# Loads and stores of an attention pass in quarters of a strip instead of whole strips, in an 8-core fp32 kernel

## The chip, the cores and the metric

The kernel runs on the 8 cores of one Trainium2 chip, one program on each core. Cores 0 to 3 lie on one die and cores 4 to 7 on the other. The time of a run is the device time of the slowest core, in microseconds (us); a core's span runs from its first to its last instruction. Each image (4 of 512 x 512 x 64, fp32) is shared by two cores: core 2i and core 2i+1 take image i, each computes the attention for the whole image, and each writes its own half of the output.

## The reference

Two layers, each added to its input. The first is window attention (windows of 8 x 8 tokens, 4 heads of 16), the second a spectral convolution with 32 x 17 modes; both work on a group-normalised input.

```
def _L0_conv_ref(vid, modulator, w_qkv, b_qkv, w_proj, b_proj):
    x = windows of 8 x 8 tokens of vid            # (t * nh * nw, 64, c)
    x = x + modulator[None]
    qkv = jnp.einsum('bnc,dc->bnd', x, w_qkv) + b_qkv
    q, k, v = jnp.split(qkv, 3, axis=-1)          # 4 heads of 16
    attn = jnp.einsum('bhnd,bhmd->bhnm', q * scale, k)
    attn = jax.nn.softmax(attn, axis=-1)
    out = jnp.einsum('bhnm,bhmd->bhnd', attn, v)
    out = jnp.einsum('bnc,dc->bnd', out, w_proj) + b_proj

def _L1_conv_ref(x, W_real, W_imag):
    spec = rfftn(x over h, w); xs = the 32 x 17 low modes of spec
    conv_modes = jnp.einsum('bimn,mnio->bomn', xs, W_real + 1j * W_imag)
    y = irfftn(conv_modes put back, all other modes 0)

x = x + _L0_conv_ref(_gn(x), ...)
x = x + _L1_conv_ref(_gn(x), ...)
```

## The kernel before

An image is cut into 64 strips of 8 rows (`S` = 64). One strip is 1 MB: 128 partitions with 2048 floats (`ROW`), 8 KB in a row. The program has four passes, each a block of its own that all engines enter and leave together.

Pass 1 reads all strips once for the statistics of the first normalisation. Pass 2, which the change is about, does the attention of all 64 strips, adds it to the input, stores the result of the second half of the strips in DRAM (`x1`), and does the forward transform of the second layer along a row (`y1`). Pass 3 mixes the modes, and pass 4 does the inverse transform and writes the output.

In pass 2 every strip comes in twice: once transposed, `x_t`, into the ring `shared` of 3 strips (`XT`), and once as rows, `x`, into the ring `xs` of 4 strips (`RING`). The work is written out by hand as a software pipeline. A step s of the loop has 8 ticks (`NC`), and in a tick each engine does one eighth of several strips:

- GpSimd (POOL) adds the modulator to strip s of `shared`, one quarter at each even tick (L889, `xt_sum`); it waits there for the whole strip's load (L887, `xt_loaded`). In the same queue it makes the masked keys (L854, `kh_ok`) that TensorE's scores need.
- TensorE (PE) does, for strip s - 1, the projections (L547, L559), the scores (L576), the transposes (L592) and the values (L609, L618), and the output projection (L648) of strips s - 2 and s - 3. The counter `qk_ps` rises by one with each tick's L547.
- VectorE (DVE) takes the maxima (L781, L785), normalises (L799) and adds the residual in `xs` (L817, `x1_ok`). Strip s - 3 is ended in ticks 0 to 4 of step s; its first three rows were done in ticks 5 to 7 of the step before.
- ScalarE (ACT) moves q and k out of PSUM (L730, `qk_ok`), does the exponentials (L692) and the squares of strip s - 3 (L740, `sq_ok`, one quarter at each odd tick), and POOL folds the same quarter (L868, `fold_ok`).

SyncE (SP) issues all DMAs in the order of its own program (`body`, from L478), and waits with the queue standing still. In step s it sends, in this order: the load of strip s + 1 of `x_t` once the projections of strip s - 2 are done (L472); for 28 of the strips the store of strip s - 3 of `x1`, once its 8 rows are ended (L507); the load of strip s + 1 of `x` into the slot of strip s - 3, once its squares and folds are done and its store has landed (L476); and four small stores of `y1` (L524). Two weight loads of 2176 KB (`early_w`, L494) stand in steps 4 and 6.

At its end each engine passes `join`: one wait for the last sum, one for each of the 4 `stored` semaphores and one for each of the 2 `y_stored`.

## Time and profile before

| | |
|---|---|
| three runs | 2889.07, 2901.08 and 3112.35 us, median 2901.08 us |
| profiled execution | 2895.22 us; the slowest core's span in it 2893.4 us |
| spans of the cores | 2865.5 to 2893.4 us |
| busy share of the span | PE 95%, ACT 71%, DVE 70%, PEld 67%, POOL 54% |
| moved in the span | 330.44 MB, 114 GB/s on average |
| pass 1 | about the first 216 us |
| pass 2 | from there to about 2632 us |
| passes 3 and 4 | the rest, some 260 us |

One execution of the program was recorded on every core. The page and the answers shown here are of the slowest, core 5, where nothing else is said. PE is TensorE's matmuls and PEld its weight loads, which run beside them. "issue" is idle time in which the engine waited for nothing that the profile shows, and SPq is SyncE's own queue. The 1.8 us between the span and the execution's time lie outside the first and last instruction.

### The profile page before, as it was taken

To read this page: it belongs to the slowest core of one execution; us is meant where nothing else is said; L and a number is where in the kernel's file an instruction comes from. 1 tells how busy PE (TensorE), PEld (TensorE's weight loads), DVE (VectorE), ACT (ScalarE), POOL (GpSimd) and SP (SyncE) were. 2 spreads that over 40 slices of the span, in tenths; PEclk is the share of its full clock that TensorE was granted. 3 is DMA by queue.
4 is the path that set the end of the run, shared out by engine and by line. 5 is a ranking of instruction groups with operands and counts; after the bars stand their busy time and mean duration, and the time that the engine had idled before them with its cause. 6 is when DMAs were issued, how large, how long until landed. Compare 5 with 4: busy or idle time off the path is not lost. (4 is left out here: it accounts for less than half of the span.)

```text
span 2893.4 us, 137318 instructions; the slowest of 8 cores (2865.5 to 2893.4 us)
## 1 busy us (share of the span) xinstructions
PE 2742.8 (95%) x57838; PEld 1938.2 (67%) x57838; DVE 2016.1 (70%) x3383; ACT 2068.3 (71%) x5095; POOL 1557.1 (54%) x2058
## 2 busy tenths in 40 slices
PE   8888999999999999999999999999999999997994
PEld 1116777777777777777777777777777777776742
DVE  8995777767677777777777777777777777771263
ACT  5656787778778788888888877888887887871110
POOL 0004666666666666666666666666666666652000
PEclk9998999999999999999999999999999999996555
DMA  9993221121111111111122222222222222215699
GB/s 314 338 313 101 84 89 64 63 63 63 63 63 63 64 54 59 62 57 59 61 78 92 92 88 82 92 93 93 93 93 92 93 92 92 78 51 192 224 324 337
DMA packets 68405, 330.44 MB, mean 114 GB/s; under 512 B 26132, under 2 KB 27028, under 8 KB 31448
## 3 DMA queue, kind: packets, MB, share of 16 engines
q1 hardware_dynamic: 67800, 321.66, 32.5%
q8 instruction: 467, 7.65, 1.1%
q14 instruction: 138, 1.13, 0.1%
HBM read 254.26 MB, written 67.37 MB: 111 GB/s over the span
## 5 line engine op out<-in xcount | busy, mean ns | idle before, releaser
L781 DVE TENSOR_REDUCE peak<-score_banks 128x8 f32<-128x512 f32 x1024 | 702.7, 686 | 601.8 <-PE score_banks L576 601.8
L854 POOL TENSOR_SCALAR k_heads<-qk_sb,b_q,head_mask 128x256 f32<-128x256 f32 x1024 | 557.8, 554 | 607.7 <-ACT qk_sb L730 607.4
L785 DVE TENSOR_TENSOR shifted<-score_banks,peak 128x512 f32<-128x512 f32 x1024 | 708.0, 691 | 35.1
L730 ACT ACTIVATE qk_sb<-qk_banks,b_q 128x512 f32<-128x512 f32 x512 | 354.6, 693 | 415.7 <-PE qk_banks L547 412.9
L592 PE MATMUL score_banks<-ident,shifted 128*128 128x128 f32 x4096 | 560.9, 280 | 11.1 <-issue 6.4
L718 ACT ACTIVATE v_diag<-v_bank 64x128 f32<-64x128 f32 x2048 | 553.2, 270 | 18.0
L692 ACT ACTIVATE probs<-score_banks 128x512 f32<-128x512 f32 x1024 | 552.4, 596 | 12.1 <-PE score_banks L592 11.8
L592 PEld LDWEIGHTS score_banks<-ident,shifted 128*128 128x128 f32 x4096 | 439.1, 140 | 102.1 <-DVE shifted L785 70.3
L880 POOL TENSOR_TENSOR sum_sq<-sum_sq,sq 128x512 f32<-128x512 f32 x256 | 326.2, 1274 | 247.2 <-ACT sq L740 247.2
L889 POOL TENSOR_TENSOR shared<-shared,mod_cur 128x512 f32<-128x512 f32 x256 | 324.9, 1270 | 194.9 <-DVE w_qk L831 194.9
L576 PEld LDWEIGHTS score_banks<-k_heads,qk_sb 32*64 32x64 f32 x16384 | 241.7, 131 | 233.5 <-issue 222.3
L576 PE MATMUL score_banks<-k_heads,qk_sb 32*64 32x128 f32 x16384 | 366.1, 281 | 13.4 <-issue 5.9
L648 PE MATMUL qk_banks<-w_out,heads 128*128 128x128 f32 x2048 | 367.0, 302 | 8.9 <-DVE xs L817 6.3
L868 POOL TENSOR_TENSOR folded<-xs 128x256 f32<-128x256 f32 x512 | 361.6, 727 | 4.7 <-DVE xs L817 4.7
L547 PE MATMUL qk_banks<-shared,w_qk 64*64 64x128 f32 x8192 | 347.0, 283 | 6.2 <-issue 6.2
L609 PE MATMUL value_bank<-probs,v_diag 128*32 128x64 f32 x16384 | 341.2, 222 | 12.1 <-issue 10.3
L648 PEld LDWEIGHTS qk_banks<-w_out,heads 128*128 128x128 f32 x2048 | 268.9, 191 | 97.7 <-issue 93.5
L559 PE MATMUL v_bank<-w_v,shared 128*128 128x128 f32 x2048 | 315.9, 277 | 9.0 <-ACT v_diag L718 5.1
L609 PEld LDWEIGHTS value_bank<-probs,v_diag 128*32 128x32 f32 x16384 | 255.1, 109 | 102.3 <-issue 101.1
L618 PE MATMUL value_bank<-probs,ones_diag 128*32 128x256 f32 x4096 | 320.2, 380 | 1.2 <-issue 1.0
L559 PEld LDWEIGHTS v_bank<-w_v,shared 128*128 128x128 f32 x2048 | 271.8, 193 | 13.0 <-issue 9.3
L547 PEld LDWEIGHTS qk_banks<-shared,w_qk 64*64 64x64 f32 x8192 | 221.0, 133 | 70.0 <-issue 8.4
(127 smaller groups left out, 2305.0 us busy)
## 6 DMA issues: line engine op xcount, KB each, us to landing
p_x<-in_x SPq DMA_DIRECT2D x64, 1024.0 KB, 7.6
shared<-in_x_t SPq DMA_DIRECT2D x64, 1024.0 KB, 5.6
xs<-in_x SPq DMA_DIRECT2D x64, 1024.0 KB, 5.6
x<-xs SPq DMA_DIRECT2D x28, 1024.0 KB, 5.6
room<-in_w_mix SPq DMA_DIRECT2D x6, 2176.0 KB, 17.2
shared<-x SPq DMA_DIRECT2D x8, 1024.0 KB, 21.1
early_w<-x SPq DMA_DIRECT2D x8, 1024.0 KB, 17.1
room<-x SPq DMA_DIRECT2D x8, 1024.0 KB, 17.0
```

The lines of the kernel that those rows point to most:

```text
L547: last = nc.tensor.matmul(qk_banks[to:to + 64, o:o + P], w_qk[rows, i, 64 * ab:64 * ab + 64], tok[rows, odd::2, :], start=True, stop=True)
L559: last = nc.tensor.matmul(v_bank[:, (2 + q) * P:(3 + q) * P], tok, w_v[:], start=True, stop=True)
L576: last = nc.tensor.matmul(score_banks[to:to + 64, o:o + P], qk_sb[rows, t % 4, odd, 0, twin, :], k_heads[rows, t % 4, odd, twin].rearrange ...
L592: last = nc.tensor.transpose(score_banks[:, o:o + P], shifted[:, t % 2, u, g, twin].rearrange("p h n -> p (h n)"), ident[:])
L609: nc.tensor.matmul(value_bank[o:o + 32, pair * N:pair * N + N], v_diag[:, t % NC, 2 * pair + g, ab].rearrange("p h k -> p (h k)"), probs[: ...
L648: last = nc.tensor.matmul(qk_banks[:, 512 * i + 3 * P:512 * i + 4 * P], tok, w_out[:], start=True, stop=True)
L692: nc.scalar.activation(probs[:, t % 2, u].rearrange("p w g a n -> p (w g a n)"), score_banks[:, 512 * u:512 * u + 512], ACT.Exp)\
L718: last = nc.scalar.activation(dst[:, :, odd, :, h, :], src[:, :, h], ACT.Copy)
L781: nc.vector.tensor_reduce(peak[:, t % 2, half], rows, axis=AX.X, op=ALU.max).then_inc(peak_ok, 1)
L785: nc.vector.tensor_tensor(shifted[:, t % 2, half].rearrange("p g w h n -> p g (w h) n"), rows, peak[:, t % 2, half].unsqueeze(3).to_broadc ...
L854: last = nc.gpsimd.tensor_scalar(k_heads[:, c % 4, :, :, h, :], qk_sb[:, c % 4, :, 1], b_q[:, 1:2], head_mask[:, h:h + 1], ALU.add, ALU.mult)
L868: last = nc.gpsimd.tensor_tensor(folded[:, eo, rows].rearrange("p r i c -> p (r i) c"), side(0), side(1), op)
```

## The change

Every transfer of a whole strip in pass 2 becomes four transfers of a quarter: 256 KB, 128 pieces of 2 KB instead of 128 pieces of 8 KB. In step s SP goes through the quarters g = 0 to 3 and sends for each the quarter of `x_t`, of `x1` (where there is one) and of `x`, with waits of their own:

- `x_t` of strip s + 1, quarter g, waits until the projections of strip s - 1 have done 2g ticks (for g = 0 this is the wait of before);
- `x1` of strip s - 3, quarter g, waits for 2g + 2 of its 8 rows;
- `x` of strip s + 1, quarter g, waits for the folds and squares of g + 1 quarters of strip s - 3, and for that quarter's store to have landed.

The readers of the rings (L817 on DVE, L889 on POOL) still wait for all four quarters of a strip. The semaphores `stored` become 16 instead of 4, and so `join` has 19 waits on each engine instead of 7. The two loads of `x_t` at the end of pass 1 are cut in the same way. The bytes and the work of the other engines stay as they were.

```diff
             for s in range(2):
-                sp.dma_start(x_transposed(shared, s), ext["x_t"][image(s, S)]).then_inc(xt_loaded[s], 16)
+                for g in range(4):
+                    part = slice(WP * N // 4 * g, WP * N // 4 * (g + 1))
+                    sp.dma_start(x_transposed(shared, s)[:, part], ext["x_t"][image(s, S)][:, part]).then_inc(xt_loaded[s], 16)
...
-        stored = [sem(f"stored{i}") for i in range(RING)]
+        stored = [[sem(f"stored{i}_{g}") for g in range(NG)] for i in range(RING)]
...
             for i in range(RING):
-                wait_apart(eng, stored[i], 16 * ((S // 2 - RING) // RING), joined)
+                for g in range(NG):
+                    wait_apart(eng, stored[i][g], 16 * ((S // 2 - RING) // RING), joined)
...
-                if live(s, 1) and s:
-
-                    wait_item(sp, qk_ps, s, -2, NC, NC)
-                    load_xt(s + 1)
...
-                if live(s, -3) and S // 2 <= s - 3 < S - RING:
-
-                    wait_item(sp, x1_ok, s, -3, PS, PS)
-                    slot = (s - 3) % RING
-                    sp.dma_start(x1[s - 3 - S // 2], xs[:, slot].rearrange("p r i a c -> p (r i a c)")).then_inc(stored[slot], 16)
-                if live(s, 1):
-                    slot = (s + 1) % RING
-                    if s >= RING - 1:
-
-                        wait_item(sp, fold_ok, s, -3, NG, NG)
-                        wait_item(sp, sq_ok, s, -3, NG, NG)
-                        if s - 3 >= S // 2:
-                            sp.wait_ge(stored[slot], ((s - 3 - S // 2) // RING + 1) * 16)
-                    load_xs(s + 1)
+                for g in range(NG):
+                    if live(s, 1) and s:
+
+                        wait_item(sp, qk_ps, s, -1, NC, 2 * g)
+                        load_xt(s + 1, g)
+                    if live(s, -3) and S // 2 <= s - 3 < S - RING:
+
+                        wait_item(sp, x1_ok, s, -3, PS, 2 * g + 2)
+                        store_x1(s - 3, g)
+                    if live(s, 1):
+                        if s >= RING - 1:
+
+                            wait_item(sp, fold_ok, s, -3, NG, g + 1)
+                            wait_item(sp, sq_ok, s, -3, NG, g + 1)
+                            if s - 3 >= S // 2:
+                                sp.wait_ge(stored[(s + 1) % RING][g], ((s - 3 - S // 2) // RING + 1) * 16)
+                        load_xs(s + 1, g)
...
-                    dve.wait_ge(loaded[slot], ((s + off) // RING + 1) * 16)
+                    dve.wait_ge(loaded[slot], ((s + off) // RING + 1) * 16 * NG)
...
-                pool.wait_ge(xt_loaded[slot], (s // XT + 1) * 16)
+                pool.wait_ge(xt_loaded[slot], (s // XT + 1) * 16 * NG)
```

The engines of computation keep their order. What moves is SP's queue. In the second half of pass 2, before, one step of it reads so (the load of `x_t`, the store of `x1`, the load of `x`, the stores of `y1`):

```order
L472 DMA shared<-in_x_t 128x2048 [waits qk_ps]
L507 DMA x1<-xs 128x2048 [waits x1_ok]
L476 DMA xs<-in_x 128x2048 [waits stored2,sq_ok,fold_ok]
L524 DMA y1<-width_modes 18x4x64 [waits y_ok]
L524 DMA y1<-width_modes 18x4x64
L524 DMA y1<-width_modes 16x4x64 x2
```

The same place now, the end of one step and the first two quarters of the next (`stored0_1` is the semaphore of quarter 1 of slot 0):

```order
L481 DMA xs<-in_x 128x512 [waits stored3_3,sq_ok,fold_ok]
L534 DMA y1<-width_modes 18x4x64 [waits y_ok]
L534 DMA y1<-width_modes 18x4x64
L534 DMA y1<-width_modes 16x4x64 x2
L476 DMA shared<-in_x_t 128x512 [waits qk_ps]
L486 DMA x1<-xs 128x512 [waits x1_ok]
L481 DMA xs<-in_x 128x512 [waits stored0_0,sq_ok,fold_ok]
L476 DMA shared<-in_x_t 128x512 [waits qk_ps]
L486 DMA x1<-xs 128x512 [waits x1_ok]
L481 DMA xs<-in_x 128x512 [waits stored0_1,sq_ok,fold_ok]
```

A group of three small transfers now stands four times in a step where one group of three large ones stood, and each group has its own waits; the next quarter of `x_t` stands behind the wait for the store of the quarter before it.

## Rows read from the trace of the kernel before

**Rows 1.** The page: head, busy times, DMA share in 40 slices.

```profile
span 2893.4 us, 137318 instructions; the slowest of 8 cores (2865.5 to 2893.4 us)
PE 2742.8 (95%) x57838; PEld 1938.2 (67%) x57838; DVE 2016.1 (70%) x3383; ACT 2068.3 (71%) x5095; POOL 1557.1 (54%) x2058
DMA  9993221121111111111122222222222222215699
```

**Rows 2.** Busy times by stretch: us, engines, clock, DMA share, GB/s.

```profile
326.25:364.42 38.17, 36.59 (x865) 27.38 (x866) 26.87 (x49) 29.93 (x78) 24.23 (x32) 1.00 0.34 119
401.33:440.99 39.66, 36.59 (x865) 27.37 (x866) 28.24 (x51) 29.81 (x78) 24.21 (x32) 1.00 0.33 114
744.01:783.69 39.68, 37.79 (x865) 28.51 (x866) 26.96 (x49) 29.92 (x78) 24.23 (x32) 0.96 0.19 62
1820.48:1856.66 36.18, 36.07 (x865) 27.26 (x866) 26.87 (x49) 29.81 (x78) 24.25 (x32) 1.00 0.26 92
289.11:2482.10 2192.99, 2153.86 (x50977) 1620.73 (x50978) 1586.62 (x2835) 1759.42 (x4602) 1430.02 (x1888) 1.00 0.23 77
2523.75:2559.93 36.18, 36.07 (x865) 27.25 (x865) 26.86 (x49) 29.82 (x78) 22.97 (x32) 1.00 0.02 5
```

**Rows 3.** SP in order of time, one step of pass 2.

```profile
434.09 0.33 SPq L476 DMA_DIRECT2D xs<-in_x  x1
435.83 1.68 SPq L524 DMA_DIRECT2D y<-width_modes  x4
440.99 0.35 SPq L472 DMA_DIRECT2D shared<-in_x_t  x1
```

**Rows 4.** PE in order of time, same place; idle time in brackets.

```profile
438.64 0.45 PE L547 MATMUL qk_banks<-shared,w_qk 64*64 64x128 f32 x8
440.48 0.45 PE L547 MATMUL qk_banks<-shared,w_qk 64*64 64x128 f32 x8 [1.39 <-issue]
```

**Rows 5.** DMA queues from 434.1 to 438.1: packets, MB, share.

```profile
q1 hardware_dynamic: 125, 1.02, 75.6%
```

**Rows 6.** DMA queues from 438.1 to 440.5.

```profile
DMA packets 342, 0.11 MB, mean 46 GB/s; under 512 B 338, under 2 KB 338, under 8 KB 338
q8 instruction: 1, 0.02, 2.4%
```

**Rows 7.** DMA queues from 1856.66 to 1892.84, one strip.

```profile
q8 instruction: 7, 0.11, 1.3%
```

**Rows 8.** The page: DMA queues, and a load's time to landing.

```profile
q8 instruction: 467, 7.65, 1.1%
shared<-in_x_t SPq DMA_DIRECT2D x64, 1024.0 KB, 5.6
```

**Rows 9.** Source line L472: time to landing, over all its loads.

```profile
DMA to landing us min/median/max: 4.8/5.6/12.5
```

**Rows 10.** SP of core 3: L472 in steps 3 and 62.

```profile
290.72 0.33 SPq L472 DMA_DIRECT2D shared<-in_x_t  x1
2473.59 0.35 SPq L472 DMA_DIRECT2D shared<-in_x_t  x1
```

**Rows 11.** Spans and granted clock of the cores.

```profile
core 3: 2886.6 us, clock 0.955
core 5: 2893.4 us, clock 0.953
```

**Rows 12.** ACT, then POOL, in order of time.

```profile
1036.03 0.69 ACT L730 ACTIVATE qk_sb<-qk_banks,b_q 128x512 f32<-128x512 f32 x1 [0.83 <-PE qk_banks L547]
...
1047.38 1.27 POOL L889 TENSOR_TENSOR shared<-shared,mod_cur 128x512 f32<-128x512 f32 x1
```

**Rows 13.** SP in order of time, a step with a store.

```profile
1513.16 0.34 SPq L507 DMA_DIRECT2D x<-xs  x1
1519.82 0.33 SPq L476 DMA_DIRECT2D xs<-in_x  x1
```

**Rows 14.** DVE, then SP, at the end of pass 2.

```profile
2631.43 0.16 DVE L842 COPY sqsum<-v_bank 128x1 f32<-128x1 f32 x1 [4.98 <-PE v_bank L677]
...
2632.97 0.34 SPq L961 DMA_DIRECT2D shared<-y  x1
```

More of the change, by code:

```diff
@@ L470, in _, with load_xt, load_xs, store_x1 @@
         def _(sp):
-            def load_xt(strip):
-                sp.dma_start(x_transposed(shared, strip), ext["x_t"][image(strip, S)]).then_inc(xt_loaded[strip % XT], 16)
-            def load_xs(strip):
-                slot = strip % RING
-                sp.dma_start(xs[:, slot].rearrange("p r i a c -> p (r i a c)"), ext["x"][image(strip, S)]).then_inc(loaded[slot], 16)
+            def load_xt(strip, g):
+                part = slice(WG * N * g, WG * N * (g + 1))
+                sp.dma_start(x_transposed(shared, strip)[:, part], ext["x_t"][image(strip, S)][:, part])\
+                    .then_inc(xt_loaded[strip % XT], 16)
+            def load_xs(strip, g):
+                slot, rows = strip % RING, slice(2 * g, 2 * g + 2)
+                sp.dma_start(xs[:, slot, rows].rearrange("p r i a c -> p (r i a c)"),
+                             ext["x"][image(strip, S)][:, ROW // NG * g:ROW // NG * (g + 1)]).then_inc(loaded[slot], 16)
+            def store_x1(strip, g):
+                slot, rows = strip % RING, slice(2 * g, 2 * g + 2)
+                sp.dma_start(x1[strip - S // 2][:, ROW // NG * g:ROW // NG * (g + 1)],
+                             xs[:, slot, rows].rearrange("p r i a c -> p (r i a c)")).then_inc(stored[slot][g], 16)
             def body(s):
-                if live(s, 1) and s:
-                    wait_item(sp, qk_ps, s, -2, NC, NC)
-                    load_xt(s + 1)
                 if s == 2:
@@ L526, in body @@
                                 .then_inc(y_stored[slot], 16)
-            load_xs(0)
+            for g in range(NG):
+                load_xs(0, g)
             for s in range(S + 3):
```

## The prediction

> **What bounds the kernel now.** I read the page first, for who is busy, then the busy times by stretch, strip by strip, then the timelines of SP, PE and the DMA queues at a slow place. The page puts PE at 95% of the span, every other engine at 71% or less, and shows that the DMA engines are nearly idle through pass 2, a tenth or two of their time, while they are full in passes 1 and 4 [rows 1]. So bandwidth cannot be what pass 2 lacks; either PE's own work or something that makes PE wait is.
>
> The strips tell which. SP issues L472 once per strip, just when PE has ended the projections of a strip, so its times are the clock of the pipeline. The fastest strips take 36.18 us with PE busy for 36.07 us: PE is the bound there and nothing is to be had but fewer matmuls. A stretch near the end, in which no strip is loaded or stored (DMA share 0.02), takes the same 36.18 us on the same 865 matmuls [rows 2]. That is the floor. From step 3 to step 62 core 5 needs 2192.99 us for 59 strips, 37.17 us each, so 59 x (37.17 - 36.18) = 58.4 us are lost above the floor. The slow strips are not slow evenly: one takes 39.66 us, another 39.68 us, others nothing extra, on the same count of instructions [rows 2].
>
> Where do they lose it? In the strip that ends at 440.99, PE stops in the middle of a group of 16 equal matmuls for 1.39 us, and the profile finds nobody that it waited for ("issue") [rows 4]. All its data are there, since it had used the same tiles a moment before. At 434.09 SP had issued a whole-strip load [rows 3]. From 434.1 to 438.1 the DMA engines moved 125 of its 128 pieces and nothing else; the one packet of the instruction queue came only after 438.1 [rows 5, 6]. Instructions are themselves brought in by DMA: 467 packets with 7.65 MB, 16 KB each, over the span [rows 8], 7 of them in a strip [rows 7], so one every 36.18 / 7 = 5.2 us. My reading: a block that is asked for early in a 1 MB transfer is held back until that transfer is nearly through, PE runs dry, and stops. The hold here is about 438.1 - 434.1 = 4.0 us, and 1.39 us of it became a stall, so PE has about 2.6 us in hand. This is an estimate from one place. It also explains the uneven strips: the 7 blocks and the transfers both recur with the strip, so they meet in the same way for several strips on end and then drift apart.
>
> **The change, part by part.** *Quarters in place of strips.* A quarter has a fourth of the packets. If the hold goes with the length of one transfer it becomes 4.0 / 4 = 1.0 us, and even two sent back to back (`x_t` and `x` of the same quarter) hold for 2.0 us, below the 2.6 us in hand. The four groups of a step are two ticks apart, 9 us, so no third one joins them; in the 28 strips with a store, the load of `x` waits for the landing of that quarter's store, which separates it from the two before. The excess of the ordinary strips then goes. Bounds: all 58.4 us of core 5, or none. I take nearly all, because the floor was reached in a strip without transfers and in strips with them, so nothing but the meeting of block and transfer is needed to explain the excess.
>
> *What does not go.* The two 2176 KB weight loads of steps 4 and 6 are not cut. Their strips took 38.17 and 39.66 us [rows 2], 38.17 + 39.66 - 2 x 36.18 = 5.5 us above the floor; I keep all of it (bounds 0 and 5.5 us, since part comes from the strip load beside them). For unlucky meetings elsewhere I leave 3 us, an estimate from nothing but the small distance between 2.0 and 2.6 us; its bounds are 0 and half of what was to be gained, 26 us. The rest of core 5's excess is 58.4 - 5.5 = 52.9 us, and the gain 49.9 us.
>
> *The clock.* One strip shows a granted clock of 0.96, one of the two slowest [rows 2]; 4% under full over 39.68 us is 3.2 us at 1.2 instead of 2.4 GHz, which costs 1.6 us. It is part of the excess already counted, and if it comes from PE's stall there it goes with it; if not, those 1.6 us stay.
>
> *The new waits on SP.* The quarters g = 1 to 3 of `x_t` are now paced by `qk_ps`; before, the whole strip was asked for at the step's start. Quarter 3 is sent after tick 5's projections, which L730 marks at 1036.03, and POOL's L889 of the next step needs it at 1047.38 [rows 12]: 11.3 us for a transfer of 256 KB, when 1 MB lands in 5.6 us as the median and 12.5 us at the worst [rows 8, 9]. So this wait is covered by 5.7 us or more. If it were not, POOL's masked keys (L854) would queue behind L889 and PE's scores behind them. Also queued behind each wait of SP are the next quarters and the `y1` stores, which nobody reads in this pass. The wait for a store's landing was about 1519.82 - 1513.16 = 6.7 us, at the head of the `x` load [rows 13]; now it stands four times, each for at most as long, within a group's 9 us. Strips of `x` are used two steps later, so nothing there is near the path.
>
> *More issues.* SP pays 0.35 us for one [rows 3], and 12 more loads and stores in 36 us are no burden to a queue that mostly waits. Smaller pieces may cost the DMA engines time; with a share of 0.26 in the fullest strips [rows 2] even twice the cost leaves half of them free. I put both at nothing.
>
> *The join.* From DVE's last copy (its end 2631.59) to SP's first issue of pass 3 at 2632.97 all engines pass 7 waits and the block's end in 1.38 us [rows 14]. Twelve more waits in parallel on five engines cost between 0 and 12 / 7 x 1.38 = 2.4 us; I take 1 us.
>
> *The sum.* Core 5: 2893.4 - 52.9 + 3 + 1 = 2844.5 us. But the slowest core counts, and the excess differs between them. Core 3 went from 290.72 to 2473.59, 2182.87 us for the 59 strips, 48.2 us over the floor [rows 10]; it can give up 48.2 - 5.5 = 42.7 us, so 2886.6 - 42.7 + 3 + 1 = 2847.9 us [rows 11]. Core 3 becomes the slowest. With the 1.8 us outside the span that is 2849.7, so **2850 us**. It stands against this execution's 2895.2 us (-1.6%) and the median of the runs shown, 2901.1 us (-1.8%). A measurement of this kernel can tell about 2% from no change, so a change that works as I think is at the edge of it.
>
> **A rule beside the rows.** The Trainium skill, "Runtime: NRT & Kernel Launch", section Instruction fetch mechanics, says that engines refill in 16 KiB blocks by a DMA queue of their own and that crossing a block is "mostly hidden". By the rule there would be no stall to remove and the time would stay at 2895 us. The row of 1.39 us disagrees in the strips where block and transfer meet; in the floor strips the trace agrees.
>
> **The rivals.**
>
> *Nothing to shorten (2895 us).* The instruction block may be late for another reason than the length of one transfer: if the DMA engines already take turns between queues, piece by piece, a block never waits for more than a piece, and cutting transfers changes nothing. The stalls would then come from somewhere else and stay. Against it speaks that no instruction packet at all ran in 4.0 us of a 5.2 us cadence while 125 data packets did [rows 5, 7]. For it, that the profile doesn't show when the block was asked for. The Trainium skill, "DMA: Bandwidth & Descriptors", section Queues, rings and completion order, states such turns at the granularity of a packet, which may be several descriptors; by the one-descriptor reading this rival holds, by a packet of a whole engine's share the forecast does. The trace shows the long hold.
>
> *Groups act as one (2870 us).* If what holds the block is the whole backlog in the queue, not one transfer, a group of three quarters holds for up to 3.0 us, over the 2.6 us in hand, and the small `y1` stores, which were still running after the load [rows 6], add to it. If half of the 52.9 us stays, core 5 ends at 2893.4 - 26.4 + 1 + 1.8 = 2870 us, others near it.
>
> *The number counts, not the length (slower, 3070 us).* If each transfer holds a block for about as long as a whole one did, because the hold is start and completion and not data, the places of collision grow from 2 or 3 a strip to 8 or 12. The excess of 58.4 us would be fourfold, 2895.2 + 3 x 58.4 = 3070 us. It decides once a quarter's hold passes the 2.6 us in hand. Against it: the hold ends as the last pieces go out, so it follows data.
>
> **How the numbers follow.** The forecast has 0.80: its own range is 2836 to 2862 us (all gone, weight loads too, on core 3: 2886.6 - 48.2 + 1.8 = 2840 us, and a few us for the opening of the pass, where four strips were asked for at once and now two and a half are; above, 12 us of unlucky meetings). Groups as one has 0.11, nothing to shorten 0.05, slower 0.04. The range of 2836 to 2880 us takes in the forecast and most of the second. Two per cent below 2901 is 2843 us, below 2895 it is 2837 us: a quarter of the forecast's weight lies there. Faster by over 2% 0.20, within 2% 0.76, slower 0.04.
>
> **What would show it.** In the profile of the changed kernel nearly every strip should take 36.2 to 36.3 us, as 1820.48 to 1856.66 does, except the two with weight loads; "issue" stalls of PE over 1 us inside a group of matmuls should be gone; the instruction queue should show 7 packets a strip and no hole of 4 us; the loads of a quarter should land in 2 to 3 us (an estimate between the issue and a whole strip's 5.6 us); POOL's L889 should never wait for a DMA. If strips still reach 38 us at places where only quarters are in flight, the theory of the length is wrong. If the strips are all at the floor and the end is still above 2860 us, passes 3 and 4 have taken it back, for instance because cores that arrive together share the memory's bandwidth there.

## The result, and the profile after it

| | before | after |
|---|---|---|
| median of 13 runs each | 2899.75 us | 2889.33 us |
| the same without the slower executions (2 and 3) | 2899.47 us | 2888.23 us |
| profiled execution | 2895.22 us | 2881.33 us |
| span, slowest core | 2893.4 us (core 5) | 2879.6 us (core 2) |

In the slower executions one die or both ran at a lower granted clock and the time was some per cent longer: ratios and, from here on, medians are of the others, and e5 below has times but no profile of an execution of that kind.

The ratio is 0.9961 [0.9947, 0.9974]: the change makes the kernel faster by 0.4%, some 11 us, where 50 us were forecast, and the time lies above the range. The page of the changed kernel (head, busy times, DMA share in 40 slices; the instruction queue; three kinds of transfer with count, size and median time to landing) stands against [rows 1, 8]:

```profile
span 2879.6 us, 138026 instructions; the slowest of 8 cores (2869.8 to 2879.6 us)
PE 2741.9 (95%) x57838; PEld 1948.0 (68%) x57838; DVE 2015.3 (70%) x3383; ACT 2063.7 (72%) x5095; POOL 1556.8 (54%) x2058
DMA  9993222222222222222223333333333233215699
...
q8 instruction: 467, 7.65, 1.1%
...
shared<-in_x_t SPq DMA_DIRECT2D x256, 256.0 KB, 3.2
xs<-in_x SPq DMA_DIRECT2D x256, 256.0 KB, 3.0
x<-xs SPq DMA_DIRECT2D x112, 256.0 KB, 4.5
```

The engines' busy times and the 467 packets of instructions are as before. A fourth of the bytes lands in 3.2 us where the whole took 5.6 us: far more than a fourth of the time. The store (`x<-xs`), sent right behind a load, takes 4.5 us; a whole one took 5.6 us.

Where the time went shows when pass 2 is cut in two: steps 3 to 34, 32 strips in which nothing is stored, and steps 35 to 61, 27 strips with a store. At the floor of 36.18 us they take 1157.8 and 976.9 us. Busy times by stretch, core 5 of before:

```profile
289.11:1488.69 1199.58, 1171.08 (x27649) 880.03 (x27650) 860.08 (x1537) 954.61 (x2497) 775.70 (x1024) 1.00 0.20 65
1488.69:2482.14 993.45, 982.82 (x23329) 740.74 (x23329) 726.58 (x1299) 804.81 (x2107) 654.32 (x864) 1.00 0.26 91
```

The same of after, core 2, and then two single strips of it, the one that begins with the weight load of step 4 and a later one:

```profile
290.28:1465.15 1174.87, 1162.91 (x27649) 875.94 (x27649) 859.69 (x1537) 951.85 (x2496) 775.92 (x1024) 1.00 0.21 66
1465.15:2468.34 1003.19, 986.65 (x23329) 742.02 (x23329) 724.90 (x1297) 803.57 (x2107) 654.31 (x864) 1.00 0.31 90
326.57:368.80 42.23, 38.91 (x865) 29.03 (x866) 26.94 (x49) 29.85 (x79) 24.23 (x32) 0.92 0.33 107
442.56:478.73 36.17, 36.07 (x865) 27.25 (x865) 26.73 (x48) 29.73 (x78) 24.24 (x32) 1.00 0.20 64
```

In the first half the time above the floor falls from 1199.58 - 1157.8 = 41.8 to 17.1 us. In the second it rises from 16.6 to 26.3 us. Over all eight cores the means are 37.9 to 14.2 and 13.0 to 28.6 us. So the change does in the first half about what it was to do, and gives more than half of that back where the stores are.

**A stall with one quarter in flight.** SP, then PE, then the DMA queues in the stretch from the load's issue to the block, core 2 of after (start, duration, engine, line; idle time in brackets):

```profile
1150.88 0.33 SPq L476 DMA_DIRECT2D shared<-in_x_t  x1
```

```profile
1154.50 0.43 PE L558 MATMUL qk_banks<-shared,w_qk 64*64 64x128 f32 x3
1155.64 0.66 PE L558 MATMUL qk_banks<-shared,w_qk 64*64 64x128 f32 x13 [0.71 <-issue]
```

```profile
q1 hardware_dynamic: 144, 0.26, 33.0%
```

The 144 packets are the quarter and nothing else, and none of the instruction queue ran in the 2.50 us from 1150.88 to 1153.38. The next stretch, 1153.38 to 1155.7, begins with it:

```profile
DMA packets 2, 0.02 MB, mean 11 GB/s; under 512 B 0, under 2 KB 0, under 8 KB 0
q8 instruction: 1, 0.02, 2.6%
```

It is the picture of [rows 4 to 6] with a quarter in the place of a strip: hold, block, and PE going on 2.3 us after the block. The quarter moved in 144 packets of which 128 are its pieces: as many pieces as the whole strip had, each a fourth as long.

**A stall with a load and a store in flight.** SP and PE of the same core in the second half:

```profile
1955.37 0.33 SPq L476 DMA_DIRECT2D shared<-in_x_t  x1
1955.74 0.43 SPq L486 DMA_DIRECT2D x<-xs  x1
```

```profile
1959.58 0.42 PE L644 MATMUL qk_banks<-folded,fwd_w 128*32 128x128 f32 x7
1960.66 0.52 PE L644 MATMUL qk_banks<-folded,fwd_w 128*32 128x128 f32 x9 [0.66 <-issue]
```

The queues from 1955.3 to 1958.4, and then to 1960.7:

```profile
q1 hardware_dynamic: 266, 0.49, 54.1%
...
shared<-in_x_t SPq DMA_DIRECT2D x1, 256.0 KB, 3.5
x<-xs SPq DMA_DIRECT2D x1, 256.0 KB, 5.1
```

```profile
q1 hardware_dynamic: 22, 0.03, 5.7%
q8 instruction: 1, 0.02, 2.6%
```

The block comes at 1958.43, 3.06 us after the first issue, when 266 of the packets of the two transfers are through.

**Which instruction stalls.** I counted PE's instructions (matmuls, weight loads and waits) through the whole trace: 1788 in a strip, some 119,700 in all, 256 to each of the 467 packets. Then every stall of over 0.3 us inside steps 3 to 62, on all eight cores:

| kernel | stalls a core | sum, us a core | place in the 256 |
|---|---|---|---|
| before | 27.9 | 24.1 | 187, in 223 of 223 |
| after | 27.1 | 20.8 | 187, in 217 of 217 |

All stand at the same place of the 256, and their median end is 2.37 us after a block's packet began. Where nothing had been sent for 6.5 us, that packet of before begins at instruction 7 in the median, and nine in ten begin between 46 instructions ahead of the border and 52 behind it (50 instructions are 1 us). The plainest reading is that a block is asked for near a border of 256 (the request itself is in no view), can be used 2.35 us after its packet begins, and is needed 187 instructions after the border, which is 3.8 us. PE then has 3.8 - 2.35 = 1.45 us in hand, give or take that spread of 1 us, not 2.6. And since 1788 = 7 x 256 - 4, the borders move by only 4 instructions from strip to strip: a transfer that stands at a bad place stands there for many strips on end.

From the first issue to the block's packet, in medians over the blocks that were held (for the four quarters at once, those whose border lies some 2 us behind the issue; at 3.5 us behind it the packet comes after 5.0 us):

| in flight | us |
|---|---|
| whole strip, 1 MB | 4.2 to 4.7 |
| quarter load | 2.3 to 2.5 |
| quarter load and quarter store | 3.2 |
| four quarters at once (e3) | 3.4 to 3.6 |
| quarter store alone (e11) | 1.75 |
| weight load, 2176 KB | 6 to 9 |

### The profile page after: what moved, and what is told of

Same layout as the page of the kernel before. It is cut to its first block and busy times, and to the rows that moved or that the text cites. A ratio compares the mean times of both kernels' runs of the same rounds, so it can differ in the third digit from the quotient of the medians.

```text
span 2879.6 us, 138026 instructions; the slowest of 8 cores (2869.8 to 2879.6 us)
## 1 busy us (share of the span) xinstructions
PE 2741.9 (95%) x57838; PEld 1948.0 (68%) x57838; DVE 2015.3 (70%) x3383; ACT 2063.7 (72%) x5095; POOL 1556.8 (54%) x2058
## 5 line engine op out<-in xcount | busy, mean ns | idle before, releaser
L900 POOL TENSOR_TENSOR shared<-shared,mod_cur 128x512 f32<-128x512 f32 x256 | 325.3, 1271 | 197.6 <-DVE w_qk L842 197.6
L570 PEld LDWEIGHTS v_bank<-w_v,shared 128*128 128x128 f32 x2048 | 271.8, 193 | 12.2 <-issue 9.4
## 6 DMA issues: line engine op xcount, KB each, us to landing
room<-in_w_mix SPq DMA_DIRECT2D x6, 2176.0 KB, 17.1
```

The lines of the kernel that those rows point to most:

```text
L570: last = nc.tensor.matmul(v_bank[:, (2 + q) * P:(3 + q) * P], tok, w_v[:], start=True, stop=True)
```

## The experiments

"First" and "second" are the time above the floor in the two halves, the mean of eight cores of the profiled execution. The kernel before ran beside each group, with medians of 2894.4 us (e1 to e4), 2898.2 (e5 to e8) and 2895.8 (e9 to e12).

| kernel | first | second | median us | ratio |
|---|---|---|---|---|
| before | 37.9 | 13.0 | 2899.47 | |
| after | 14.2 | 28.6 | 2888.23 | 0.9961 [0.9947, 0.9974] |
| e1_few_loads | 4.8 | 1.5 | 2843.90 | 0.9836 [0.9812, 0.9861] |
| e2_store_whole | 13.9 | 17.6 | 2872.01 | 0.9931 [0.9906, 0.9955] |
| e3_at_once | 15.2 | 21.1 | 2882.05 | 0.9957 [0.9942, 0.9972] |
| e4_aligned | 6.5 | 6.5 | 2852.01 | 0.9862 [0.9842, 0.9883] |
| e5_misaligned | – | – | 2877.50 | 0.9927 [0.9902, 0.9951] |
| e6_shift | 13.2 | 28.0 | 2902.58 | 1.0019 [0.9994, 1.0044] |
| e7_aligned2 | 2.6 | 4.6 | 2847.44 | 0.9815 [0.9773, 0.9857] |
| e8_halves_aligned | 5.9 | 4.2 | 2853.37 | 0.9833 [0.9791, 0.9875] |
| e9_shift_before | 27.3 | 41.7 | 2921.92 | 1.0089 [1.0061, 1.0117] |
| e10_worst | 31.4 | 40.0 | 2917.99 | 1.0075 [1.0046, 1.0105] |
| e11_apart | 14.4 | 12.2 | 2871.02 | 0.9908 [0.9884, 0.9933] |
| e12_by_partition | 28.6 | 35.9 | 2917.88 | 1.0067 [1.0028, 1.0105] |

### Number or data: e1

```diff
-                part = slice(WG * N * g, WG * N * (g + 1))
+                part = slice(WG * N * g, WG * N * g + (WG * N if strip < XT else FEW))
```

and the same for the load of `x`; `FEW` is 32, a sixteenth of the part.

> The changed kernel, but from the fourth (x_t: third) strip on each quarter load of the attention pass brings only 32 of its 512 floats per partition; number, order and waits of the transfers stay, the stores stay whole quarters, and the output is not the reference's. Theory A (TensorE stalls when a 16 KB instruction block is asked for while a transfer is in flight, and a transfer's hold is a fixed part of about 1.7 us from its issue plus its data, 0.8 us for a quarter): the hold of a load falls from 2.5 to about 1.8 us, close to what TensorE has in hand (1.45 us), so the strips of the first half, which have only loads, are all at 36.2 to 36.3 us, and the strips with stores keep most of their excess, since a store's hold stays; about 2880 us. Theory B (only the number of transfers counts): all strips as in the changed kernel, 2889 us, and its 1.1 us stalls in strips 24 to 32 remain. Theory C (something else than transfers makes TensorE late): no change, 2889 us.

Measured: 2843.90 us. The two halves on core 7:

```profile
289.26:1453.72 1164.46, 1157.52 (x27649) 873.99 (x27649) 859.75 (x1537) 955.58 (x2496) 775.10 (x1024) 1.00 0.06 13
1453.72:2431.66 977.94, 974.63 (x23329) 736.27 (x23330) 725.41 (x1297) 806.18 (x2106) 653.96 (x864) 1.00 0.13 38
```

The loads of one of its strips, 443 to 480 us (count, size, median to landing):

```profile
xs<-in_x SPq DMA_DIRECT2D x4, 16.0 KB, 1.7
shared<-in_x_t SPq DMA_DIRECT2D x4, 16.0 KB, 1.7
```

With twelve sends a strip, all waits of the change and four quarter stores, the second half is 1.0 us above its floor of 976.9 on this core, 1.5 in the mean. So neither the number nor the waits nor the stores by themselves cost more than that; the data of the loads is needed for the loss. What is left is in the first half, where the weight loads are. PE stalls 2.4 times a core. The expectation of 2880 us missed: it had the stores keep the second half slow, and it had a load's hold fall to 1.8 us, where the blocks whose border lies 0.5 to 1.5 us behind the issue of such a load of `x_t` come 1.3 us behind the issue, in the median.

### Stores and loads together: e2, e11

e2 leaves the loads in quarters and sends the store whole, after three quarters of `x_t`; the four quarters of `x` follow its landing. e11 adds one wait to the changed kernel, so that a store goes out a tick behind its load:

```diff
                     if live(s, -3) and S // 2 <= s - 3 < S - RING:
+                        wait_item(sp, qk_ps, s, -1, NC, 2 * g + 1)
                         wait_item(sp, x1_ok, s, -3, PS, 2 * g + 2)
                         store_x1(s - 3, g)
```

> The changed kernel with the stores of x1 whole again (one transfer of 1 MB once the strip is ended; in those 28 steps the four quarter loads of x follow it together at the step's end, in the others they stay as changed). Theory A: a 256 KB store holds a block nearly as long as a 1 MB one (issue to block 3.2 us with its load beside it), so four of them per strip were what brought the loss of the second half; with one per strip the second half falls from about 30 us of excess per core to 10 to 16, the first half stays at about 12, the time is about 2873 us. Rival (the stores are not the cause): 2889 us.

> The changed kernel with the store (and the load of x behind it) of each quarter one tick behind the load of x_t, so that a store and a load of x_t are never in flight together. Theory A: 256 KB alone hold a block for about 2.4 us, a load and a store together for 3.2 us; with the pairs gone the second half falls from about 30 us of excess per core to 10 to 15: about 2872 us. Rival (it is the number of transfers, 12 a strip): the same as the changed kernel or slower, since a strip then has 12 separate sends, 2889 us.

Measured: the second half falls from 28.6 to 17.6 us in e2 and to 12.2 us in e11, with the first half unmoved (13.9 and 14.4). The halves of e11 on core 7:

```profile
291.02:1466.25 1175.23, 1162.04 (x27649) 875.30 (x27649) 860.29 (x1537) 954.38 (x2496) 775.29 (x1024) 1.00 0.22 66
1466.25:2457.41 991.16, 982.05 (x23329) 739.77 (x23330) 725.70 (x1297) 805.07 (x2107) 654.20 (x864) 1.00 0.30 91
```

Its transfers in the strip from 1955 to 1991 us (count, size, median to landing), and then those of after, core 2, in the same stretch:

```profile
shared<-in_x_t SPq DMA_DIRECT2D x4, 256.0 KB, 3.2
x<-xs SPq DMA_DIRECT2D x4, 256.0 KB, 2.5
```

```profile
x<-xs SPq DMA_DIRECT2D x4, 256.0 KB, 5.0
xs<-in_x SPq DMA_DIRECT2D x4, 256.0 KB, 3.5
```

The store lands in 2.5 instead of 5.0 us, on the same twelve sends in a strip. It is the pair that costs, about 16 us of the second half. That a load and a store of 256 KB hold a block for 3.2 us and each alone for 2.4 and 1.75 agrees with it.

### Cut, or spread: e3, e12

e3 cuts every transfer in four and sends the four at once, with the waits and at the places of before; e12 does the same with other quarters, 32 partitions of 8 KB instead of 128 of 2 KB:

```diff
-                part = slice(WG * N * g, WG * N * (g + 1))
-                sp.dma_start(x_transposed(shared, strip)[:, part], ext["x_t"][image(strip, S)][:, part])
+                part = slice(P // NG * g, P // NG * (g + 1))
+                sp.dma_start(x_transposed(shared, strip)[part], ext["x_t"][image(strip, S)][part])
```

> The changed kernel's quarters, 2 KB pieces and all, but sent with the waits of the kernel before: four quarters of one kind back to back. Theory A1 (a block waits for the whole backlog on the DMA engines): as the kernel before, 2895 to 2905 us, block packets 4 to 5 us after the first issue. Theory A2 (a block waits only for the transfer that is being served): blocks slip in after 2 to 2.5 us, excess about 15 to 25 us per core, 2865 us. If the pieces of 2 KB themselves cost, it is over 2905 us.

> Quarters sent together with the waits of the kernel before, as in the kernel that had quarters of 2 KB pieces at once (2882 us), but a quarter is now 32 partitions with whole pieces of 8 KB. Theory A2 (a block slips in between two transfers): four transfers instead of one are what helps, so again about 2882 us. Rival (the small pieces are what lets a block in earlier, since the engines take turns by a number of pieces): as the kernel before, 2897 us.

Measured: e3 15.2 and 21.1 us, 2882.05 us. Spreading the quarters over the strip, the larger part of the change, brings nothing over cutting them; in the first half the two are alike, and in the second, where spreading sets a store behind each load, it costs 7.5 us. e12 is slower than before. e3's time lies between the two that were expected for it (2865 and 2895 to 2905 us), e12's above both of its own (2882 and 2897 us). The pages, e3's and then e12's:

```profile
shared<-in_x_t SPq DMA_DIRECT2D x256, 256.0 KB, 4.0
```

```profile
shared<-in_x_t SPq DMA_DIRECT2D x256, 256.0 KB, 5.1
```

So four transfers in the place of one don't let the block in by being four. Small pieces, or the spread over all partitions, do. The two differ in both, and in e12 the loads are slower too and PE goes on 2.7 us behind a block's packet where it is 2.4 elsewhere, so which of them it is stays open.

### Place: e4, e10, e5, e7, e8

e4, e10 and e5 keep the order of SP and the size of before and only make each of the three sends of a step wait for a point of PE's program. A table gives, for each signal that PE raises in a step, its instruction; the send waits for the first signal that is `PHASE` or more behind a border of 256, and no two sends share a block:

```diff
+            def wait_point(s, off):
+                if s < 4 or s > 62:
+                    return
+                at = max(PE_AT20 + PE_STEP * (s - 20) + off, BLOCK * (last[0] + 1) + PHASE)
+                last[0], name, count = pe_point(at, PHASE)
+                if name:
+                    sp.wait_ge(points[name], count)
...
+                    wait_point(s, -212)
                     load_xt(s + 1)
```

(993 ahead of the store, 1324 ahead of the load of `x`.) e4 has PHASE 0, e5 190, e10 150. e7 has -20, the weight loads in four parts each and the `y1` stores at a point too; e8 is e7 with halves of a strip.

> The kernel before, whole transfers of 1 MB with 8 KB pieces, but each of the three transfers of a step also waits for a counted point of TensorE's program that lies just behind a border of 256 TensorE instructions (16 KB), where the next block has just been asked for; TensorE's own program is untouched. Theory A: no block is asked for early in a transfer, so strips 5 to 60 take 36.2 to 36.4 us whatever the transfers' size, and the excess falls from 59 to about 10 us: 2845 to 2855 us. Rival (it is the traffic itself, or its spreading, that slows TensorE): 2900 us as before.

> The same as the aligned kernel (whole 1 MB transfers, each waiting for a counted point of TensorE's program), but the points lie 190 or more instructions behind a border of 256, so just ahead of the next block's request. Theory A: most transfers now go out about 0.6 us before a block is asked for and hold it for some 4 us, of which TensorE has 1.45 us in hand: about 2.4 us lost by two in three of 150 transfers, 240 us over the aligned kernel's 2852, so 3050 to 3130 us. Rival (what helped was only that transfers were spaced by added waits): about 2852 us, since number, size and spacing are the same.

> The aligned kernel with its points 150 or more instructions behind a border. In the trace of the kernel before, the loads issued 144 to 215 instructions behind a border went with a stall of 0.7 to 1.2 us each, those issued 0 to 130 behind one with 0.1 to 0.3 us, and in the kernel with points at 190 and more the sends fell mostly outside that stretch. Theory A: about 150 transfers with 0.8 us more each, 120 us over the aligned kernel: 2940 to 2990 us. Rival (added waits and their spacing made the aligned kernel fast): about 2852 us.

> The aligned kernel with three refinements: the points lie 20 instructions ahead of the border instead of at it, the y1 stores get a point of their own, and the two 2176 KB weight loads of steps 4 and 6 go in four parts at points. Theory A: the 5 us of steps 3 to 6 and part of the 5 to 15 us left in other strips go: 2843 to 2850 us against 2852. If the y1 stores or the weight loads don't hold blocks, no difference.

> As the refined aligned kernel, but every strip transfer in two halves of 512 KB, each at its own border, so six of the seven blocks of a strip have one transfer behind them. Theory A: a half holds for about 3.1 us, which ends well before the next request even if it goes out 2 us late, so no strip loses anything: 2840 to 2846 us. If the fixed part of a transfer is what matters, twice the transfers make it worse than whole ones, above 2852 us.

Measured: e4 2852.01, e10 2917.99 us, from the same number of transfers of the same size with the same kind of wait: 66 us for the place alone, 58 of them in the strips (71.4 against 13.0 us), which is as much as core 5 had to give in all. e10's worst place, SP and then PE of core 2, and the queues from 448.6 to 453.8 and then to 456.4:

```profile
448.62 0.35 SPq L509 DMA_DIRECT2D shared<-in_x_t  x1
```

```profile
456.35 0.32 PE L649 MATMUL value_bank<-probs,v_diag 128*32 128x64 f32 x8 [1.95 <-issue]
```

```profile
q1 hardware_dynamic: 140, 1.05, 57.8%
...
shared<-in_x_t SPq DMA_DIRECT2D x1, 1024.0 KB, 5.7
```

```profile
q8 instruction: 1, 0.02, 2.6%
```

The block's packet comes 5.2 us after the issue, behind the whole MB, and 3.8 us after the block's border, which PE passes at 449.99. In e4 (core 7) the same load goes out at 445.73, with the block's packet right behind it, from 445.73 to 446.2, before the first of the data:

```profile
445.73 0.35 SPq L509 DMA_DIRECT2D shared<-in_x_t  x1
```

```profile
q8 instruction: 1, 0.02, 14.5%
q14 instruction: 1, 0.01, 6.8%
```

and PE does not stall there. e10 has 37.5 stalls a core with 42.4 us, e4 7.5 with 5.6 us; all 360 of them stand at instruction 187. e7 is the fastest of the kernels that load all their data, 2847.44 us or 1.85% under before [0.9773, 0.9857]. Its halves on core 2:

```profile
291.59:1453.10 1161.51, 1156.64 (x27649) 873.63 (x27649) 859.51 (x1537) 951.44 (x2496) 776.01 (x1024) 1.00 0.20 66
1453.10:2435.15 982.05, 977.94 (x23329) 737.79 (x23330) 725.39 (x1297) 802.72 (x2107) 654.67 (x864) 1.00 0.26 92
```

e8, with twice as many transfers of half the size, took 2851.2 to 2853.6 us where e7 took 2846.6 to 2849.4, and its expectation was 2840 to 2846: once the place is right, cutting brings nothing more and seems to cost a little.

e5 missed widely: 2878 us where over 3050 was expected. I had taken 190 for the worst place. With points up to 81 instructions apart, most of its sends fall at 190 to 255, and many of them so late that the next block has been asked for before the data moves. In the profiles of before, e4 and e10 together, a load of `x_t` issued at 144 to 191 is followed by 0.7 to 0.9 us of stalls, one at 192 to 223 by 0.4 to 0.5, and one issued later by 0.2 or less. The first of these stretches lies ahead of e5's points; e10 covers it, and even e10 came out below its 2940.

### Phase: e6, e9

Both put 128 waits that are met at once ahead of pass 1's first matmul, which moves all later work by half a block:

```diff
             pe.wait_ge(avg_loaded, 16)
+            for _ in range(128):
+                wait_apart(pe, set_up, 1, passed)
```

> The changed kernel with 128 waits that are already fulfilled put ahead of TensorE's first matmul of pass 1, half a block of 256 instructions. TensorE executes 1788 instructions in a strip, 4 short of 7 blocks, so the borders move by 4 instructions from strip to strip and by 256 in 64 strips. Theory A: the slow strips move by 32: what strips 3 to 23 had (near nothing) is now found in the second half and the loss of strips 24 to 63 in the first, weaker there for want of stores; total excess per core about 15 to 35 us instead of 42, 2865 to 2885 us. Rival (the slow strips are slow because of stores, or because of what the other cores do at that time): the pattern stays where it was, 2889 us.

> The kernel before, whole transfers and its own waits, with 128 fulfilled waits (half a block of instructions) ahead of TensorE's first matmul; they cost some 13 us at the start of pass 1, as the same waits did in the changed kernel. In the kernel before both loads of a step go out at the same place of a block (instruction 1536 = 6 x 256 apart), and that place moves by 4 instructions a strip, so the slow strips are about 5 to 22. Theory A: the shift of 128 moves them by 32 strips, to 37 to 54, and strips 8 to 31 come down to the excess that strips 32 to 55 had (about 5 us per 8 strips and less), whatever else is sent there; the time is about 2912 us, of which 13 are the waits. Rival (the early strips are slow for another reason, such as what the other cores do): the pattern stays, with about 15 us of excess in strips 8 to 15.

Measured: e6 (on the changed kernel) 13.2 and 28.0 us, as without it, and 2902.58 us where 2865 to 2885 was expected: the slow strips did not move. The time added is the waits themselves. PE's first matmul, in e6 and then in after, on core 2:

```profile
22.30 1.87 PE L258 MATMUL p_row_ps<-p_zero,ones 128*1 128x512 f32 x2 [22.30 <-issue]
```

```profile
3.00 1.87 PE L256 MATMUL p_row_ps<-p_zero,ones 128*1 128x512 f32 x2 [3.00 <-DMA group_avg<-in_group_avg]
```

It starts 19.3 us later, and step 3 starts some 14 us later in the mean, since pass 1 has slack. The run could not tell the theories apart: the four groups of after stand at 41, 85, 167 and 215 behind a border, and 128 further on at 169, 213, 39 and 87, which is nearly the same set. e9 (on the kernel before, with two or three sends a strip) does tell: its slow strips move. Its halves on core 3, against the 1157.8 and 976.9 us of the floor:

```profile
305.69:1491.02 1185.33, 1167.07 (x27649) 879.84 (x27650) 860.13 (x1537) 953.64 (x2496) 776.01 (x1024) 1.00 0.20 66
1491.02:2513.44 1022.42, 990.65 (x23329) 744.12 (x23329) 725.91 (x1297) 804.90 (x2107) 654.80 (x864) 0.99 0.25 88
```

By groups of steps, in us over the floor, the mean of the cores (a step here runs from its first matmul of the projections to the next step's, and the halves come out within 1 us of the table above):

| steps | 3 to 7 | 8 to 15 | 16 to 23 | 24 to 31 | 32 to 39 | 40 to 47 | 48 to 55 | 56 to 61 |
|---|---|---|---|---|---|---|---|---|
| before | 11.4 | 10.7 | 8.7 | 5.4 | 4.2 | 3.1 | 1.8 | 4.8 |
| e9 | 11.9 | 4.5 | 1.8 | 6.0 | 14.7 | 15.4 | 9.7 | 5.1 |

The hump that began at step 3 now begins at step 35, 32 strips or 32 x 4 = 128 instructions later (the 11.9 at the start holds the weight loads), and the small one of before at steps 59 to 62 now stands at 27 to 30. The time of 2922 us is above the 2912 that was expected. So the 13.0 us of before in the second half were luck of its phase: half a block on, the same strips lose 41.7 us. The changed kernel, whose sends stand all round the block, loses some 42 us at either phase, the kernel before 50.9 at one and 69.0 at the other.

## Why the prediction was wrong

**What bounds the kernel.** Right: the floor of 36.18 us, the time above it, and what takes it. All 223 stalls of over 0.3 us stand where a late block is missed, and e1, without most of the data, and e7, with all of it but at other places, nearly reach the floor.

**The step that failed is the hold and PE's time in hand:** "If the hold goes with the length of one transfer it becomes 4.0 / 4 = 1.0 us, and even two sent back to back (`x_t` and `x` of the same quarter) hold for 2.0 us, below the 2.6 us in hand." A quarter holds for 2.3 to 2.5 us, a load with a store for 3.2 us, and PE has 1.45 us. The hold does not go with the bytes, for two reasons. The 4.0 us of [rows 5] run from the issue, and the first packet of a load of `x_t` starts only 0.94 to 0.98 us after it, at every size (medians over the first half, in before, after and e1). And "A quarter has a fourth of the packets" is false: it has the same 128 pieces. Their last one ends 4.6 us after the issue for the 1 MB of before, 2.6 us for 256 KB and 1.3 us for the 16 KB of e1. So the data take 3.6 us for the whole and 1.7 us for a fourth of it, nearly half. The time in hand came from the same place: the 2.6 us were 4.0 - 1.39, as if the block had been asked for at the issue. It had not: the stall of [rows 4] begins at 439.09, its border was 3.8 us earlier, at 435.3, and the packet came at 438.1, so the block was 2.8 us late for a stall of 1.39 us. By one place alone, hold and lateness cannot be told apart; with them 1.0 against 2.6 us looked safe, when 2.4 against 1.45 us is not.

**"I take nearly all"** of the excess to go, a gain of 49.9 us. What went was 13.8 us from the slowest span, and in the mean of the cores 50.9 - 42.8 = 8.1 us. The first half gave 23.7 us and the second took 15.6 us. The reason given, that strips with transfers had reached the floor, is no reason: they had reached it by their place behind the border.

**The groups of three.** The separation of load and store was wrongly read. The store's landing keeps the load of `x` from the two before it, but `x_t` and `x1` are sent 0.37 us apart. By e11 this pair costs 28.6 - 12.2 = 16.4 us. The rival "groups act as one" had this mechanism, and its 2870 us lies within 20 us of the result; it was given 0.11. Its size was wrong as well, because the single quarters, which were to cost nothing, also stall.

**Weight loads.** Kept at 5.5 us. On core 2 the strips of steps 4 and 6 took 42.23 and 37.59 us, together 7.5 us over. Right in kind.

**Its own signs** were met. It wrote that the theory of the length is wrong "if strips still reach 38 us at places where only quarters are in flight". Of 456 strips without a weight load on the eight cores, 28 take over 38 us, all in the second half, where the quarters go in pairs (before: 30, of which 28 in the first half). PE's stalls of over 1 us were to be gone and went from 67 to 49, and a quarter lands in 3.0 to 3.2 us, not 2 to 3.

**SP's waits and POOL.** Right. POOL's L900 (L889 before) waited once in pass 2, for the first weights, and never for a load:

```profile
L900 POOL TENSOR_TENSOR shared<-shared,mod_cur x256: 1252/1273/1281, 220.7 to 2534.7; 128x512 f32<-128x512 f32 x128
its engine sat idle before it (us, times) until:
  DVE w_qk L842: 197.6, 1
```

**The join.** Taken at 1 us, bounds 0 to 2.4. From the end of DVE's L853 to SP's first issue of pass 3 it is now 2622.76 - 2619.57 = 3.19 us, where [rows 14] had 1.38, and it is 3.2 us on all eight cores: 1.8 us for 12 waits, 0.15 us each.

**The rivals.** "The number counts, not the length" is refuted by e1: the same number, and 6.3 us left. "Nothing to shorten" is refuted by e3: cutting alone brings 14.5 us. But the first of them was right in part: 1.0 of the 2.4 us for which a quarter holds a block pass before its first packet.

**The clock.** The strip of step 4 on core 2, with a granted clock of 0.92 in the mean, has both levels, 2.4 and 1.2 GHz, in it. PE stood still from 331.66 to 334.88, and the stretch behind that, with one after 341, reads:

```profile
334.88:338.00 3.12, 3.12 (x66) 1.98 (x74) 0.00 (x0) 2.03 (x7) 0.00 (x0) 0.50 0.45 163
341.00:345.00 4.00, 4.00 (x104) 2.96 (x96) 2.07 (x4) 3.58 (x10) 2.32 (x3) 1.00 0.23 70
```

The strip's PE is busy for 38.91 us and not 36.07, so some 2.8 of its 6.1 us above the floor are matmuls that took longer, and 3.2 us are the stall. Of the 472 strips of after on the eight cores, this one and three others are below the full clock (before: 14), and beside each fall of the clock in them PE had stalled for 1.7 to 3.2 us.

**The rules beside the trace.** The Trainium skill, "Runtime: NRT & Kernel Launch", section Instruction fetch mechanics, gives 256 instructions to a block; the trace agrees, 1788 a strip in 7 packets. Its "mostly hidden" is true of e1 (6.3 us) and not of e10 (71.4 us on the same instructions): it depends on what else is in the queues. The Trainium skill, "DMA: Bandwidth & Descriptors", section Queues, rings and completion order, says that a DMA engine empties a whole packet of descriptors from one queue before it turns to another (a packet in that sense is a group, not one of the profile's). The trace agrees for a 1 MB transfer, whose 128 pieces are 8 for each of 16 engines: the block came behind all of it. For four quarters at once the block came after 3.4 to 3.6 us, which is behind more than one transfer, so a turn after each transfer is not what this trace shows.

## What to carry to other kernels

Where one engine runs through a long unrolled program and idles for "issue" in the middle of equal work, count its instructions: if the stalls stand at one place of every 256, its blocks come late behind other DMAs. Send the large transfers just behind a border, by a wait on that engine's own signals, before cutting them; here that took 2899 to 2847 us, and cutting alone to 2882 us. Before a transfer is cut, count the pieces that are left: these quarters had as many as the whole. Compare two versions of such a kernel only with their phase in mind: 128 idle instructions changed the kernel before by 18 us in the strips alone, and no part of the work had changed.

## What the runs showed of the chip beyond that

- A strip loses more than PE's stall in it: 24.1 us of stalls over 0.3 us stand in 50.9 us above the floor, 20.8 in 42.8 us. Around 1154.93 the stall is 0.71 us and the tick 1.11 us longer; the 16 matmuls on both sides of it show 0.43 + 0.66 us, where the same group undisturbed (1958.98 on that core) shows 0.67. So a part of the loss stands in PE's busy time and not in its idle time: 1171.08 - 32 x 36.07 = 16.8 of the 41.8 us in the first half of before. Why the records read so was not tried.
- 256 KB in pieces of 2 KB land in 3.0 us alone, 1 MB in pieces of 8 KB in 5.6 us, 16 KB in 1.7 us. With the same 128 pieces, the time is far from proportional to the bytes.
- A store of 256 KB sent 0.37 us behind a load of the same size takes 4.5 us to land, and 2.4 us when it is sent a tick later; the load hardly changes, 3.2 and 3.0 us.
- A wait that is already met costs PE 19.3 / 128 = 0.15 us in e6, and about the same in the join, 1.8 / 12 = 0.15 us.
